# Two attention layers with experts: each router run by groups of eight token tiles inside the attention ahead of it

**Profiler page.** One profiled execution on the slowest core, in us unless ns is written; L12 is line 12 of the kernel. 1 busy time (PEld: TensorE's weight loads), 2 busy tenths in 40 slices (PEclk: granted clock), 3 DMA queues, 4 the chain that ended last, 5 costly groups with the idle time before them and its releaser, 6 DMA issues. The chain is left out here.

```text
span 1580.2 us, 25446 instructions
## 1 busy us (share of the span) xinstructions
PE 1342.3 (85%) x7555; PEld 1015.4 (64%) x7556; DVE 1007.8 (64%) x2329; ACT 614.1 (39%) x1194; POOL 448.5 (28%) x573
## 2 busy tenths in 40 slices
PE   5889886269999999844999999999999726999996
PEld 3335435246666666412778888787878626999996
DVE  4685663832222222467899999899999864666663
ACT  2432331011121212213555655556565314567553
POOL 2110100022222222333344443434342204343321
PEclk9988796569999999977999999999999857999999
DMA  5000001732222222011011111111110134344300
GB/s 154 2 1 27 27 9 66 272 137 63 60 60 62 60 63 56 28 33 40 14 35 49 37 44 42 39 48 37 49 34 31 49 136 153 114 160 132 102 19 6
DMA packets 76767, 100.69 MB, mean 64 GB/s; under 512 B 18788, under 2 KB 63584, under 8 KB 76292
## 3 DMA queue, kind: packets, MB, share of 16 engines
q1 hardware_dynamic: 64195, 67.14, 12.8%
q0 software_dynamic: 11648, 32.14, 7.0%
q10 hardware_dynamic: 832, 0.26, 0.1%
HBM read 67.91 MB, written 31.46 MB: 63 GB/s over the span
## 5 line engine op out<-in xcount | busy, mean ns | idle before, releaser
L1131 ACT ACTIVATE e_hT<-e_hT_ps 128x512 f32<-128x512 f32 x72 | 44.1, 612 | 250.7 <-PE e_hT_ps L1087 250.6
L1109 PE MATMUL e_y_ps<-e_w,e_hT 128*128 x576 | 133.5, 385 | 0.3 <-ACT e_hT L1131 0.3
L1095 PE MATMUL e_h_ps<-e_w,e_xT 128*128 x288 | 132.4, 603 | 0.9 <-ACT e_xT L1125 0.9
L1551 PE MATMUL a_work<-a_wq,a1m_xT 128*128 128x512 f32 x256 | 125.8, 617 | 2.4 <-ACT a1m_xT L1646 2.4
L1165 DVE TENSOR_TENSOR e_y<-e_y_ps,e_b_b 128x256 f32<-128x256 f32 x72 | 30.6, 424 | 146.9 <-PE e_y_ps L1109 146.9
L1109 PEld LDWEIGHTS e_y_ps<-e_w,e_hT 128*128 128x128 f32 x576 | 106.6, 190 | 18.4 <-issue 5.0
L1159 DVE TENSOR_TENSOR e_h<-e_h_ps,e_b_b 128x512 f32<-128x512 f32 x72 | 49.8, 691 | 95.3 <-PE e_h_ps L1095 95.3
L2034 PE MATMUL e_y_ps<-e_w_hi,e_hT_hi 128*128 128x256 f32 x320 | 91.8, 287 | 12.8 <-DVE e_hT_lo L2165 12.8
L1474 POOL TENSOR_TENSOR a1m_oT_lo<-a1m_oT,a1m_oT_hi 128x512 fp32r<-128x512 f32 x64 | 80.0, 1270 | 77.0 <-ACT a1m_oT_hi L1653 77.0
L1579 PE MATMUL a_o_ps<-a_v_rows,a1m_eT 128*128 (+3 forms) x704 | 97.3, 294 | 1.8 <-ACT a1m_eT L1676 1.8
L1579 PEld LDWEIGHTS a_o_ps<-a_v_rows,a1m_eT 128*128 128x128 f32 x704 | 94.1, 191 | 2.8 <-ACT a1m_eT L1676 2.8
(11 more groups left out here) (282 smaller groups left out, 3539.0 us busy)
## 6 DMA issues: line engine op xcount, KB each, us to landing
x_sb<-in_L_ffn_w_dram SPq DMA_DIRECT2D x16, 1024.0 KB, 8.2
y_scratch<-e_y SPq DMA_DIRECT2D x72, 128.0 KB, 1.7
xn_scratch<-a0m_xn SPq DMA_DIRECT2D x4, 1024.0 KB, 4.5
e_w<-in_L_ffn_W_dram SPq DMA_DIRECT2D x2, 2048.0 KB, 10.3
e_w<-in_L_ffn_W_dram SPq DMA_DIRECT2D x4, 1024.0 KB, 15.4
xm_scratch<-a1m_xn SPq DMA_DIRECT2D x32, 128.0 KB, 1.8
xm_scratch<-x_sb SPq DMA_DIRECT2D x32, 128.0 KB, 1.8
out_dram<-x_sb SPq DMA_DIRECT2D x32, 128.0 KB, 1.8
```

The lines of the kernel that those rows point to most:

```text
L1095: last = pe.matmul(h_ps[:, b, :], xT[:, b, k * P:(k + 1) * P], w1[:, k, es[b], :], start=(k == 0), stop=(k == KC - 1))
L1109: last = pe.matmul(y_ps[:, b, 0:D], hT[:, b, j * P:(j + 1) * P], w2[:, j, es[b], :], start=(j == 0), stop=(j == HC - 1))
L1551: last = pe.matmul(bank, xT[:, j * P:(j + 1) * P], wq[:, j, u * 512:(u + 1) * 512], start=(j == 0), stop=(j == KC - 1))
```

**Starting point.**

| | us |
|---|---|
| median of 3 runs | 1583.91 |
| lowest and highest | 1579.66, 1584.91 |
| the profiled execution's own time | 1581.91 |
| its span in the trace | 1580.2 |
| TensorE busy with matmuls | 1342.3 (85%) |
| VectorE busy | 1007.8 (64%) |
| ScalarE busy | 614.1 (39%) |
| GpSimd busy | 448.5 (28%) |

**Computes.**

```python
def _L0_ffn_ref(x, gate, W1, b1, W2, b2):      # 8 experts, the 2 best for each token
    raw_gate = softmax(x @ gate)
    topk_scores, topk_idx = jax.lax.top_k(raw_gate, 2)
    gate_topk = one_hot(topk_idx).sum(-2) * raw_gate
    gate_topk = gate_topk / jnp.maximum(gate_topk.sum(-1, keepdims=True), 1e-12)
    expert_out = relu(x @ W1[e] + b1[e]) @ W2[e] + b2[e]        # H = 512
    return einsum('bte,betd->btd', gate_topk, expert_out)

def _L1_ffn_ref(inputs, gate_w, w1, b1, w2, b2):   # the best of 8 experts, up to a capacity
    capacity = ceil(1.25 * T / num_experts)                     # 640
    probs = softmax(tokens @ gate_w.T)
    mask = one_hot(argmax(probs, axis=-1))
    ranks = cumsum(mask, axis=0) - 1.0                          # place of a token in its expert
    keep = (ranks < capacity) * mask
    ...                                                         # DFF = 1024, times probs

x = x + _L0_xattn_ref(_layernorm(x), ctx, ...)     # softmax over the query axis
x = x + _L0_ffn_ref(_layernorm(x), ...)
x = x + _L1_xattn_ref(_layernorm(x), ctx, ...)
x = x + _L1_ffn_ref(_layernorm(x), ...)
```

**Change tried.** Both routers are taken apart. For each row of eight tiles, the softmax, choice and ranks are computed inside the attention, in later slots of the same engines: the ranks of a row add to counts of the rows before. In router 0 every expert gets a region of T + 128 places in a table in DRAM, in router 1 one of CAP places. GpSimd writes each token's number into its place by an indirect DMA for each tile and choice. For router 0 a short block, `list_tiles`, then reads back the tiles that are in use; for router 1 the experts read the whole table (token, target row and gate), 12 bytes for each place. The weights of experts 0 are loaded at the start of attention 0's main part, the weights of the first expert of experts 1 late in attention 1's, and expert 1's weights and the biases once experts 1 have begun. All rows of both attentions, and the first three pairs of experts 0, are written out in place of loops. The centring of `wk` moves from the start of experts 0 to behind its third pair, with the moving of the places from regions to packed tiles. Some buffers of attention 1 lie in the space of the weights of experts 0.

```diff
+def route_choice(dve, chain, r, c, k, i, N, E):
+    left = r.p2 if k else r.p
+    best = r.gates[k][:, N * i:N * i + N] if r.K == 2 else r.tokens[:, N * i:N * i + N, 2].bitcast(F32)
+    chain.link(dve.tensor_reduce(best, left[:], AX.X, ALU.max))
+    chain.link(dve.tensor_tensor(r.t1[:], left[:], per_token(best, N, E), ALU.is_equal))
+    chain.link(dve.tensor_tensor(r.t2[:], r.t1[:], per_expert(c.iota_e, N, E), ALU.mult))
+    chain.link(dve.tensor_reduce(r.m1[:], r.t2[:], AX.X, ALU.min))
+    hot = r.hot[k][:, N * i:N * i + N, :]
+    chain.link(dve.tensor_tensor(hot, per_expert(c.iota_e, N, E), per_token(r.m1[:], N, E), ALU.is_equal))
...
+def count_ranks(pe, r, c, ps):
+    N, E = r.TB, r.E
+    hot = r.hot_all[:, :, :].rearrange("p i e -> p (i e)")
+    pe.matmul(ps[:, 0:N * E].rearrange("p (i e) -> p i e", e=E), c.ones[:], per_expert(r.counts, N, E),
+              start=True, stop=False, skip_group_check=True)
+    for s in range(1, N):
+        pe.matmul(ps[:, s * E:N * E], c.ones[:], hot[:, 0:(N - s) * E], start=False, stop=False, skip_group_check=True)
+    return pe.matmul(ps[:, 0:N * E], c.lower[:], hot, start=False, stop=True, skip_group_check=True)
...
+def list_tiles(nc, steps, r, c, ident, tab_dram, E, T, TILES, load):
...
+        @block.gpsimd
+        def _(pool):
+            pool.memset(r.token[:, TILES:TILES + 1], 0)
+            pool.wait_ge(row_ready, 1)
+            pool.indirect_dma_start(table[:], None, tab_dram.rearrange("(t p) a -> t (p a)", p=P),
+                                    bass.IndirectOffsetOnAxis(ap=own_row[0:TILES, :], axis=0)).then_inc(table_in, 16)
...
 # attention 0, GpSimd
-                with pool.Fori(0, NB) as n:
-
+                def list_tokens(i):
+                    pool.wait_ge(slots_ready, 2 * i + 2)
+                    for t in range(TB * i, TB * i + TB):
+                        for k in range(2):
+                            pool.indirect_dma_start(tab0_dram, bass.IndirectOffsetOnAxis(ap=r0.slot[k][:, t:t + 1], axis=0),
+                                                    r0.tokens[:, t:t + 1], None).then_inc(r0.scattered, 16)
+
+                for n in range(NB):
+                    if n == NB - 1:
+                        pool.wait_ge(consts.blanked, 32)
+                        list_tokens(0)
...
+                for i in range(1, NB):
+                    list_tokens(i)
+                pool.wait_ge(r0.scattered, 16 * 2 * TB * NB)
...
 # attention 0, VectorE, inside a row
+                        if has(n - 2):
+                            if u == 0:
+                                dve.wait_ge(freed["z"], n - 1)
+                                z = z_all[:, TB * (n - 2):TB * (n - 1), :]
+                                route_differences(dve, chain, r0, z, TB, E)
+                            if u == 1:
+                                route_probabilities(dve, chain, r0, n - 2, TB, E)
+                                route_choice(dve, chain, r0, consts, 0, n - 2, TB, E)
+                            if u == 2:
+                                route_choice(dve, chain, r0, consts, 1, n - 2, TB, E)
+                            if u == 3:
+                                route_gates(dve, chain, r0, n - 2, TB)
+                            if u == 6:
+                                place_tokens(n - 2)
...
 # experts 0, VectorE
-            dve.wait_ge(a1.wk_in, 16)
-            centre(dve, chain, a1.wk, means, HD1)
             def split_wo():
                 dve.wait_ge(wo_hi_ready, 1)
                 dve.tensor_tensor(a1.wo_lo[:], wo[:], a1.wo_hi[:].bitcast(F32), ALU.subtract)
+                dve.wait_ge(a1.wk_in, 16)
+                centre(dve, chain, a1.wk, means, HD1)
+                for k in range(2):
+                    chain.link(dve.tensor_tensor(region[:], r.hot[k][:], per_expert(r.moved, NT, E), ALU.mult))
+                    chain.link(dve.tensor_reduce(moved_by[:], region[:], AX.X, ALU.add))
+                    chain.link(dve.tensor_tensor(r.slot[k][:], r.slot[k][:], moved_by[:], ALU.subtract))
...
 # attention 1, VectorE, inside a slot (one tile)
+                    if routed(n):
+                        if k == 5:
+                            dve.wait_ge(freed["z"], TB * n)
+                            route_differences(dve, chain, r1, z_all[:, TB * (n - 1):TB * n, :], TB, E)
+                        if k == 6:
+                            route_probabilities(dve, chain, r1, n - 1, TB, E)
+                            route_choice(dve, chain, r1, consts, 0, n - 1, TB, E)
+                            dve.tensor_copy(r1.hot_all[:], r1.hot[0][:, TB * (n - 1):TB * n, :]).then_inc(r1.hot_ready, 1)
...
+                        if routed(n) and k == 6:
+                            place_tokens(n)
...
 # attention 1, GpSimd
+                    if has(n, k - LISTED) and TB * n + k - LISTED < NT - TB:
+                        list_token(TB * n + k - LISTED)
...
+                program(slot)
+                for t in range(NT - TB, NT):
+                    list_token(t)
+                pool.wait_ge(r1.scattered, 16 * NT)
...
 # the order of the rows of attention 1
-            def program(eng, slot, chain=None, per_row=0):
-
+            def program(slot):
                 for k in range(TB - AHEAD, TB):
                     slot(-1, k)
-                for k in range(TB):
-                    slot(0, k)
-                with eng.Fori(1, NB - 1) as n:
...
+                for n in range(NB):
                     for k in range(TB):
                         slot(n, k)
-                if chain:
...
-                for k in range(BEHIND):
+                for k in range(BEHIND + 2):
                     slot(NB, k)
...
 # experts 1
+        table = sb("table", [P, E * CT, 3], I32)
...
         def _(sp):
+            sp.dma_start(table[:], tab_dram.rearrange("(t p) c -> p t c", p=P)).then_inc(table_in, 16)
+            load_experts_1(sp, w, W1, b1, W2, b2, E, D, H, KC)
...
+            pool.wait_ge(table_in, 16)
             for b in range(2):
                 gather(0, b)
...
+            split_expert_0_high(act, w, SIZE)
             act.wait_ge(b1_turned, 1)
...
             dve.wait_ge(w.b_in, 32)
+            dve.wait_ge(table_in, 16)
             for q in range(CHUNKS // 2):
                 split(0, 0, q)
```

More of the change, by code:

```diff
@@ L7 @@
+import math
 from contextlib import ExitStack
@@ L23, with __init__, settle @@
 FAR = 8192.0
+class Steps:
+    def __init__(self, sem):
+        self.sem, self.done = sem, 0
 class Chain:
-    def __init__(self, eng, sem, base=0):
-        self.eng, self.sem, self.base, self.n = eng, sem, base, 0
+    def __init__(self, eng, steps):
+        self.eng, self.steps, self.sem = eng, steps, steps.sem
     def step(self, ins):
         ins.then_inc(self.sem, 1)
-        self.n += 1
+        self.steps.done += 1
+    def settle(self):
+        self.eng.wait_ge(self.sem, self.steps.done)
     def link(self, ins):
         self.step(ins)
[L39 to L48, removed]
+        self.settle()
 def rsqrt(dve, chain, out, v, tmp):
@@ L133, in build_layers @@
[L133 to L143, removed]
+            r0 = router_of(nc, "r0", routes, consts, 2, E, T, E * T, TB, NT)
@@ new lines, in build_layers @@
+            a1 = attention_1_weights(nc, routes, D, KC, INNER)
+            with ExitStack() as bias:
+                experts_0_bias(nc, bias, w0, E, H0)
+                list_tiles(nc, steps, r0, consts, ident, tab0_dram, E, T, TILES0,
+                           lambda sp: load_bias_0(sp, w0, b10, E, H0))
+                experts_0(nc, steps, xn_dram, y0_dram, ident, r0, w0, b20, E, D, H0, KC, TILES0, a1, Wq1, Wk1, Wv1, Wo1, HD1)
+            a1.space = w0.space
+            w1 = experts_1_raw(nc, top, x_sb, D, H1, KC)
@@ L474, in output, with logits, ranks @@
                     last.then_inc(full["out"], 1)
[L476 to L479, removed]
+                def logits(n, i):
+                    pe.wait_ge(freed["x2"], 4 * i + 4)
+                    ps = take(n, "z", 0)
+                    for t in range(TB):
                         for k in range(KC):
-                            last = pe.matmul(ps[:, t * E:(t + 1) * E], x2T[:, k, (TH * h + t) * P:(TH * h + t + 1) * P],
+                            last = pe.matmul(ps[:, t * E:(t + 1) * E], x2T[:, k, t * P:(t + 1) * P],
                                              gate_sb[:, k, :], start=(k == 0), stop=(k == KC - 1))
                     last.then_inc(full["z"], 1)
+                def ranks(n, i):
+                    pe.wait_ge(r0.hot_ready, i + 1)
+                    count_ranks(pe, r0, consts, take(n, "rk", 0)).then_inc(full["rk"], 1)
                 def row(n):
@@ L509, in row @@
                             turn(n, "x2", 2 + k, xn2, xn2_ready, n - 1)
-                        for h in range(2):
-                            logits(n, h, n - 1)
-                    if isinstance(n, int) and n == 0:
+                        logits(n, n - 1)
```

(117 more changed lines are left out.)

499 lines of the change are left out of this document (203 added, 296 removed).

**Effect.** New time over old: 1.0313, so slower.

The changed kernel took 1632.12 us (median, 1629.72 to 1634.82), against 1583.03 us for the kernel before in the same comparison: a ratio of 1.0313, 95% interval 1.0288 to 1.0338. That is 49 us slower. The profiled execution's span is 1630.9 us.

The account below looks back on a forecast made before the run. The prediction took two gaps where experts can't start, 47.5 and 52.0 us, as what the change acts on. Minus 8, 3, 3, 6 and 7, plus 4, 6 and 8, gave minus 9 from 1583.9: 1575 us, from 1553 to 1597.

Parts of the forecast that it names:

- The first router: Last logits of attention 0 to finished token list: 39 us instead of 47.5, minus 8.
- The landing: Behind the first router's 16 scatters, ahead of list_tiles: 3 us for the list stores to land.
- The issuing of the lists: GpSimd's indirect DMAs at 1.24 us each: 16 scatters 20 us in the first gap, eight 10 in the second.
- Routing inside attention 0: Routing in attention 0's dependent chain: plus 6 us over two rows; loops gone, minus 3.
- Routing inside attention 1: Some 4.5 us of routing for each of three batches hides badly: plus 8 us, against minus 6 for the loop.
- the strongest way to the other side: VectorE passes all routing on to both attentions and bias load stalls second experts: plus 20, 1600 us; slower 0.26.
- a stall of the second experts by their bias load: Experts 1: bias load behind expert 1's weights stalls them; part of the plus 20 us case, 1600 us.
- The gain of written-out rows: Loops gone in both attentions: minus 3 us in attention 0, minus 6 in attention 1.
- Gathers no longer beside 8 MB of weights: First gap: gathers no longer fight the 8 MB of weights, minus 3 us.
- Centring behind the third pair: Experts 0: key centring moved behind the third pair holds VectorE up, plus 4 us.
- The second router: Second router's first step to first hidden matmul behind it: 45 us instead of 52, minus 7.

**Why the prediction was wrong.**

The prediction was 1575 us, 9 less than before; 1632 was measured, 49 more. The main cause is the lists that GpSimd writes by indirect DMA: without them the changed kernel took 1558.3 us, 73.8 us less, and would have been 25 us faster than the kernel before. Taking out the dense routers' stages gave back 57 us; the lists took more than that. Of the 57 us between forecast and measurement, 15.5 lie at the first router, 16 on the way to the last logits of attention 0 and 12.6 in attention 1; the rest is in small terms.

- **The first router: 39 us forecast from the last logits to the token list, 55.2 measured (47.7 before).** The landing is the first step that failed. The 39 us were summed as 8 us of routing, 20 of issuing 16 list DMAs, 3 for their landing and 8 for reading the tiles back. Measured were 7.8, 20.1, 19.6 and 7.8: three terms held, and the landing was more than six times its size. For 18.8 us of it no engine had anything to do and no DMA packet was recorded. With the same pieces of 4 bytes spread to 512 bytes apart, in a table of their own, the wait was 6.9 us and the kernel took 1606.4 us, 25.8 less; with pieces of 512 bytes, 7.0 us and 1604.6. So the slow part was writing tiny pieces side by side into a small table. The price of issuing was taken from gathers of long rows in the kernel before, and it held; the 3 us had no row at all, as the kernel before had no store of such pieces. The Trainium skill (DMA: Bandwidth & Descriptors, Specifications) says that below 512 bytes a DMA engine reads, modifies and writes. Here 4-byte pieces that lie apart were as fast as 512-byte ones within 2 us, so size alone was not the price, and the measurement decides. Whether neighbouring pieces wait for each other, or the small table is slow as a whole, no run separates.
- **The issuing of the lists was right in size, and that was the warning.** 1.27 us for each of the last 16 and the last 8 lists is 30 us of GpSimd alone behind the last logits, with TensorE idle; with the spread pieces, which no longer drain slowly, the lists still cost 48 us against none. The prediction set these 30 us against the 47.5 and 52.0 us of the dense routers. With the waits behind them, 55.2 and 48.6 us came of it.
- **Routing inside attention 0: 6 us forecast for two rows, minus 3 for the loops.** This is the second step that failed, together with the same term in attention 1. The last logits came 19.2 us later. Written-out rows alone, in the kernel before, brought them 4.5 us earlier, so the cost is larger still; without lists they came 13.3 us later than before, and 17.8 us later than with written-out rows alone. Three groups of tiles are routed ahead of the last logits and not two: the third runs behind the last exponentials, and from these to the last logits it was 43.5 us without lists against 35.5 with written-out rows alone. Doing softmax and choice three times over, 14.2 us more of VectorE's work, moved the last exponentials by 16.1 us. VectorE's share of busy time there (133 of 227 us in the kernel before) said little, as its operations sit in a chain that ScalarE and TensorE wait for.
- **Routing inside attention 1: 8 us forecast, minus 6 for the loop.** From first to last exponentials it took 14.6 us more. Of the three tiles with a routing in them two took 20.3 us instead of 15.9, and the third, the last tile, 16.9 instead of 12.6, for about 4.9 us of operations; the first took 24.3 with 4.1 us of operations added. The prediction took two fifths of 13.5 us to be hidden where VectorE was busy 465 of 505 us; almost nothing was. The forecast named routing passed on in full as half of the strongest way to the other side, at 1600 us, and that half came true. The other half, a stall of the second experts by their bias load, didn't: from their first hidden matmul to the end it was 263.4 us instead of 261.5. The lists' drain was not in that price.
- **The gain of written-out rows: 9 us forecast for both attentions.** Right in size: the kernel before with written-out rows took 1572.9 us, 10.8 less. The traces place 4.5 us ahead of the last logits of attention 0, where 3 were forecast, and 2.9 between the exponentials of attention 1, where 6 were.
- **Gathers no longer beside 8 MB of weights: minus 3 forecast.** Nothing came: from the token list to the first hidden matmul it is 15.9 us, where it was 15.7. Five other loads of 1 MB still start with the experts, between 346.9 and 349.5 us; that they are the reason is not shown.
- **Centring behind the third pair: plus 4 forecast.** Experts 0 took 8.8 us more from first to last hidden matmul. TensorE stood 8.88 us for it, and with the centring moved back to the start the kernel took 1625.5 us, 6.6 less.
- **The second router: minus 7 forecast.** It came to minus 3.4 us (48.6 instead of 52.0). The wait behind the last list was 10.6 us where 3 were forecast for landing and barrier, and the table of 5,120 pieces came back in 5.4 us where 10 were.

The sum then is: the dense routers' stages out, minus 57 us (two gaps of 63.3 and 53.9 us in the kernel before with written-out rows, 31.7 and 28.3 us in the changed kernel without lists); written-out rows, minus 11; routing on VectorE, plus 35 (17.8 us to the last logits of attention 0 and 17.0 between first and last exponentials of attention 1, from the same two kernels, against 6 and 8 in the forecast); experts 0, with the centring, plus 10 on the way to attention 1. That is about minus 23, where minus 25 was measured without lists, and the lists turn it into plus 49.

**What to carry to other kernels.**

Work that is cut into pieces and moved into a busy stage was not hidden here, as the engine that got it was in the chain of that stage: look at how one tile's period changes, not at the busy share. An indirect store had three prices, the issuing on GpSimd for each DMA, the landing, and what it did to stores beside it; the first two fell due behind the last group, where nothing covered them. For a table of small entries that is written by scattered stores it is worth trying a layout in which entries of one store don't lie side by side. Here that alone was 22 to 26 us, but the runs that show it don't read the spread table back, and what that costs was not measured.

**What the runs showed of the hardware.**

- Scattered 4-byte stores to neighbouring places in DRAM held up the end of the block by 19.6 us, and the three stores of 1 MB beside them took 20.6 to 26.3 us to land, where the one ahead of them took 4.5; with the places 512 bytes apart, in a larger table, the wait was 6.9 us and the median of the four stores 4.8 us.
- The last packet of those 4-byte stores was recorded 18.8 us before the wait for them ended; with the places apart it was 6.1 us. Idle DMA rows in the profile did not mean that the wait for a store was over.
- A DMA that read 5,120 pieces of 12 bytes in DRAM was done in 5.4 us.
- Loops on every engine around rows of eight tiles cost 10.8 us in the two attentions together (4 to 12 by the interval); where the loop of attention 1 goes round, one tile took 17.9 us instead of 15.9.
